# A conv-sequence layer: the last 33 frequencies turned through a DRAM scratch, token loads moved to GpSimd, one evacuation moved

**Profiler page.** The page is one execution under the profiler, slowest core; times in us unless marked ns, Lnnn a source line. Parts: engine busy times, 40 slices in busy tenths (PEclk is TensorE's granted clock), DMA queues, the critical chain, the costliest instruction groups (busy, mean ns, idle before and its releaser), DMA issues.

```text
span 687.7 us, 13708 instructions; the slowest of 8 cores (682.5 to 687.7 us)
## 1 busy us (share of the span) xinstructions
PE 616.3 (90%) x4768; PEld 589.3 (86%) x4768; DVE 458.9 (67%) x1008; ACT 450.5 (66%) x977; POOL 408.7 (59%) x469
## 2 busy tenths in 40 slices
PE   0289898999899999999889999999899999699697
PEld 0239898899889999899889999899889999699587
DVE  6283475768775577678765577588765577578675
ACT  7145776678766766688766666588766666388443
POOL 1032499656375599566375699466375699366264
PEclk9997999999999999999999999999999999899799
DMA  8848700110077700100087600100186100000023
GB/s 195 195 127 135 170 1 2 43 31 2 1 227 221 207 2 1 49 25 1 18 248 209 182 2 1 50 23 2 41 267 204 61 0 2 0 1 1 1 109 135
DMA packets 40252, 54.93 MB, mean 80 GB/s; under 512 B 17766, under 2 KB 29760, under 8 KB 39728
## 3 DMA queue, kind: packets, MB, share of 16 engines
q1 hardware_dynamic: 40064, 51.16, 26.7%
q10 hardware_dynamic: 120, 2.89, 2.0%
HBM read 37.11 MB, written 16.93 MB: 79 GB/s over the span
## 4 chain that ended last, share of the span: by engine, by line
PE 72%; DMA 9%; DVE 7%; POOL 6%; issue 3%; ACT 2%; SPq 1%; DVEq 0%; POOLq 0%; ACTq 0%
PE ps L934 9%; PE ps L785 8%; PE ps L860 6%; PE ps L861 5%; PE ps L862 5%; PE ps L822 5%; PE ps L827 4%; PE ps L823 4%; PE ps L824 4%; PE ps L845 4%; POOL x L514 4%; DMA G<-in_bi_dram 4%; DMA out_dram<-turn 4%; PE ps L909 3%; PE ps L808 3%
## 5 line engine op out<-in xcount | busy, mean ns | idle before, releaser
L514 POOL TENSOR_TENSOR x<-x,turn 100x322 f32<-100x322 f32 x128 | 158.8, 1264 | 20.7 <-DVE turn L1219 19.9
L493 POOL TENSOR_TENSOR gates<-G,gates 64x256 fp32r<-64x256 f32 x168 | 119.9, 714 | 85.2 <-ACT gates L605 78.2
L540 POOL TENSOR_TENSOR parts<-turn,parts 128x400 fp32r<-128x400 f32 (+1 forms) x84 | 85.6, 1020 | 66.7 <-ACT parts L694 65.6
L1219 DVE TENSOR_TENSOR turn<-ps,turn 100x322 f32<-100x322 f32 x128 | 63.2, 494 | 63.7 <-ACT turn L614 63.4
L614 ACT ACTIVATE turn<-ps 100x322 f32<-100x322 f32 x128 | 56.3, 441 | 68.1 <-PE ps L827 67.9
L860 PE MATMUL ps<-gates,parts 128*100 128x256 f32 x324 | 96.4, 298 | 3.1 <-DVE parts L1237 1.7
L861 PE MATMUL ps<-gates,parts 128*100 128x256 f32 x324 | 92.1, 284 | 0.0
L862 PE MATMUL ps<-gates,parts 128*100 128x256 f32 x324 | 91.7, 283 | 0.0
L822 PE MATMUL ps<-Wh,parts 128*100 128x322 f32 x256 | 83.4, 326 | 2.9 <-DVE parts L1209 2.1
L1304 DVE TENSOR_TENSOR turn<-ps,w1c 128x400 f32<-128x400 f32 (+1 forms) x84 | 46.9, 558 | 51.6 <-PE ps L909 48.2
L694 ACT ACTIVATE parts<-turn 128x400 fp32r<-128x400 f32 (+1 forms) x84 | 44.2, 526 | 56.5 <-DVE turn L1304 56.1
(11 more groups left out here) (152 smaller groups left out, 1550.8 us busy)
## 6 DMA issues: line engine op xcount, KB each, us to landing
out_dram<-turn SPq DMA_DIRECT2D x80, 200.0 KB, 2.9
xring<-in_xc_dram SPq DMA_DIRECT2D x30, 400.0 KB, 5.5
x<-in_xt_dram SPq DMA_DIRECT2D x60, 192.0 KB
x<-in_xt_dram ACTq DMA_DIRECT2D x1, 2712.0 KB
toep<-kdram SPq DMA_DIRECT2D x8, 224.0 KB, 6.8
xring<-in_xc_dram SPq DMA_DIRECT2D x7, 200.0 KB, 6.6
G<-in_xc_dram SPq DMA_DIRECT2D x1, 1400.0 KB, 11.5
turn<-in_xc_dram SPq DMA_DIRECT2D x1, 1250.0 KB, 14.0
```

Of the source, the lines that this page charges most:

```text
L493: pool.tensor_tensor(gates[r, GL + at:GL + at + n, r], G[r, GP * g:GP * g + n, :], gates[r, GH + at:GH + at + n, r].bitcast(F32), ALU.subt ...
L514: pool.tensor_tensor(dst, dst, glu[s % 2][0:TK].rearrange("p c f -> p f c"), ALU.add).then_inc(residual_added, 1)
L540: pool.tensor_tensor(vl[:, g % VSLOTS, 0:n, :], vw[:, g % 2, 0:n, :], vh[:, g % VSLOTS, 0:n, :].bitcast(F32), ALU.subtract).then_inc(v_low ...
```

**Starting point.**

- median of 3 runs: 691.43 us
- profiled execution, its own time: 689.59 us
- span of its slowest core (core 4): 687.7 us
- PE busy: 616.3 us (90%)
- DVE, ACT, POOL busy: 458.9, 450.5, 408.7 us
- PE matmul groups L808 (transposes of the last 33): 33.9 us, 256 of them
- POOL L502 (low part of the last 33), 64 of them: 30.7 us
- ACT L623 and L624 (high parts of the last 33), 64 each: 20.3 and 20.2 us
- PE's first wait: for the last weights (in_bi_dram): 30.5 us
- HBM read, written: 37.11 MB, 16.93 MB

**Computes.**

```python
b, c, f, t = x.shape                       # 8, 64, 161, 400
u = x.transpose(0, 3, 1, 2).reshape(b * t, c, f)
y = _s4d(u, ...)                           # below
x = y.reshape(b, t, c, f).transpose(0, 2, 3, 1) + x
g = jax.nn.sigmoid(_conv2d(_layernorm(x, w0, b0), Wg, bg, 0))
x = _conv2d(x, Wi, bi, 0)
y = _conv2d(_layernorm(x * g, w1, b1), Wc, bc, 1)      # 3 taps along f

# _s4d: a causal convolution of length 64 along the channels for each frequency (by FFT),
# plus u * Dskip, then
y = jax.nn.gelu(y, approximate=False)
y = jnp.einsum('ch,bhl->bcl', Wout, y) + bout[None, :, None]   # 161 -> 322 frequencies
y = y[:, :H] * jax.nn.sigmoid(y[:, H:])
```

**Patch.** The last 33 frequencies (groups 16 to 20) are now convolved first, with the Toeplitz block as the stationary operand, so that they come out with channels on the partitions. Gelu goes there, ScalarE makes one high copy and GpSimd one low part for each of the 5 groups of a chunk; SyncE stores high, low and high again into a DRAM scratch `zdram` laid out by frequency, and loads it back, 112 rows (33 high, 33 low, 33 high, ones) by 4 channels at a time, into 4 slots. ScalarE copies each into `zrT` as before, from SBUF in place of PSUM. The transposes L808, the copies L623 and L624 and the 64 small differences L502 are gone. The order of SyncE's queue is new; the x loads are one group each. The token loads of later chunks are issued by GpSimd, two groups in one DMA. The late tokens of chunk 0 are loaded once all weights have landed. The last group's evacuation in a chunk is moved into the next chunk's mixing.

```diff
-XUNITS = [(0, 2), (2, 2), (4, 2), (6, 1)]
+XUNITS = [(i, 1) for i in range(XSLOTS)]
...
-TOKEN_PARTS = NG
+TOKEN_PARTS = -(-NG // 2)
...
+KR_LOADED = 112
+RSLOTS = 4
+FIRST_REST = H0 // (2 * GP)
+REST_UNITS = NG - FIRST_REST
+RING_UNITS = REST_UNITS - 1
+UNIT_GROUPS = list(range(FIRST_REST, NG)) + list(range(FIRST_REST))
+REST_HIGHS_AT = 6
+BLOCKS_AT = 14
...
-TOEP_AT = [0, GP] + [KPAIRS * k for k in range(1, NKCH)] + [PAIRS]
-TOEP_PARTS = list(zip(TOEP_AT, TOEP_AT[1:]))
+LAG_ORDER = [4, 5, 0, 1, 2, 3]
+TOEP_PARTS = [(64, 70), (70, 81), (0, 14), (14, 28), (28, 42), (42, 56), (56, 64)]
...
+        zrest = sb("zrest", [P, LG * TK])
+        rest_rows = [a.rearrange("p (l t) -> p l t", l=LG)
+                     for a in (zrest[:, :], turn[:, OEND + 2 * GP * TK:OEND + 3 * GP * TK],
+                               turn[:, GP * TK:2 * GP * TK], turn[:, 2 * GP * TK:3 * GP * TK])]
+        at = C * H0
+        rest_z, rest_h, rest_l = [], [], []
+        for u in range(REST_UNITS):
+            n = pairs_of(FIRST_REST + u)
+            rest_z.append(zt[:, at:at + n * TK].rearrange("p (n t) -> p n t", n=n))
+            at += n * TK
+            if u < RING_UNITS:
+                rest_h.append(groups_in(4 + u % 2, 1)[:, 0])
+                rest_l.append(groups_in(6 + u % 2, 1)[:, 0])
...
+        zdram = nc.dram_tensor("zdram", [KR_LOADED, C, TK], F32, kind="Internal").ap()
...
-            def load_tokens(j, g):
-
-                f0, f1 = 2 * GP * g, min(F, 2 * GP * (g + 1))
-                sp.wait_ge(v_transposed, NG * (j - 1) + g + 1)
-                for r0, r1 in zip(TOKEN_ROWS, TOKEN_ROWS[1:]):
-                    sp.dma_start(x1[r0:r1, f0:f1, :], xt[j, r0:r1, f0:f1, :]).then_inc(tokens_in, 16)
+                    sp.wait_ge(s4d_done, NG * j + at + n - XSLOTS)
+                sp.dma_start(xring[:, slot, 0:pairs_of(g), :], xc[j, :, GP * g:GP * g + pairs_of(g), :]).then_inc(x_in[u], 16)
+
+            def store_rest(j, u):
+
+                if u == 0 and j:
+                    for s in range(RSLOTS):
+                        sp.wait_ge(rest_in[s], 16 * (NLG // RSLOTS) * j)
+                g = FIRST_REST + u
+                stored_by = rest_stored[u % 2 if u < RING_UNITS else 2]
+                for kind, src, ready in ((0, rest_h, rest_highs_ready), (1, rest_l, rest_lows_ready), (2, rest_h, rest_highs_ready)):
+                    sp.wait_ge(ready, REST_UNITS * j + u + 1)
+                    for h in range(2 if freqs_of(g) > 1 else 1):
+                        row = HR * kind + 2 * GP * u + h
+                        sp.dma_start(bass.AP(zdram.tensor, row * C * TK, [[TK, C], [2 * C * TK, pairs_of(g)], [1, TK]]),
+                                     src[u][C * h:C * h + C].bitcast(F32)).then_inc(stored_by, 16)
+
+            def load_rest(j, i):
+
+                if j == 0 and i == 0:
+                    sp.wait_ge(rest_ones_stored, 16)
+                if i == 0:
+                    for s in range(2):
+                        sp.wait_ge(rest_stored[s], ring_stores(j + 1, 0))
+                    sp.wait_ge(rest_stored[2], 16 * 3 * (j + 1))
+                if i >= RSLOTS:
+                    sp.wait_ge(rest_evacuated, NLG * j + i - RSLOTS + 1)
+                elif j:
+                    sp.wait_ge(rest_evacuated, NLG * j)
+                elif i:
+                    sp.wait_ge(s4d_done, NG)
+                if i in (2, 3):
+                    sp.wait_ge(out_stored[i - 1], stored(j, 0))
+                sp.dma_start(rest_rows[i % RSLOTS][0:KR_LOADED], zdram[:, LG * i:LG * i + LG, :])\
+                  .then_inc(rest_in[i % RSLOTS], 16)
...
+            store_rest(0, 0)
+            store_rest(0, 1)
...
             sp.wait_ge(gate_rows_stored, 32)
             for r0, r1 in zip(TOKEN_ROWS, TOKEN_ROWS[1:]):
                 sp.dma_start(x1[r0:r1, 0:F_EARLY, :], xt[0, r0:r1, 0:F_EARLY, :]).then_inc(first_tokens_in, 16)
+            for u in range(2, REST_UNITS):
+                store_rest(0, u)
...
@@ -435,9 +508,19 @@
                 if more:
                     for u in range(len(XUNITS)):
                         load_x(j + 1, 0, u)
+                for i in range(2 if j else 0, NLG):
+                    load_rest(j, i)
+                if more:
+                    store_rest(j + 1, 0)
+                    store_rest(j + 1, 1)
                     for u in range(len(XUNITS) - 1):
                         load_x(j + 1, 1, u)
+                    for u in range(2, REST_UNITS):
+                        store_rest(j + 1, u)
                 for step in range(NG + 3):
+                    if more and step == BLOCKS_AT:
+                        load_rest(j + 1, 0)
+                        load_rest(j + 1, 1)
                     if more and step == 1:
                         load_x(j + 1, 1, len(XUNITS) - 1)
                     for u, (slot, n) in enumerate(XUNITS):
@@ -446,8 +529,6 @@
                             load_x(j + 1, 2, u)
                     if step >= 3:
                         store(j, step - 3)
-                    if more and step < NG:
-                        load_tokens(j + 1, step)
 
             for s in range(OSLOTS):
                 sp.wait_ge(out_stored[s], stored(NCHUNK, 0))
@@ -477,12 +558,22 @@
             pool.memset(Rg[:, :], 0.0).then_inc(rank_rows_cleared, 1)
             step(pool.memset(Lsrc[:, :], 0.0))
             step(pool.memset(Lsrc[:, WIN + K_ONE:WIN + K_ONE + 3], 1.0))
...
+            def rest_low(j, u):
+
+                pool.wait_ge(rest_highs_ready, REST_UNITS * j + u + 1)
+                pool.tensor_tensor(rest_l[u], rest_z[u], rest_h[u].bitcast(F32), ALU.subtract).then_inc(rest_lows_ready, 1)
...
-                def low(i):
-
-                    pool.wait_ge(rest_highs_ready, NLG * j + i + 1)
-                    pool.tensor_tensor(zr[0:TK, (i + 1) % 2, :, HR:2 * HR], z[0:TK, LG * i:LG * i + LG, H0:F],
-                                       zr[0:TK, (i + 1) % 2, :, 0:HR], ALU.subtract).then_inc(rest_lows_ready, 1)
...
+                            if not tail and g == REST_HIGHS_AT + 2:
+                                rest_low(j + 1, 2)
+                                rest_low(j + 1, 3)
                     pool.wait_ge(norm_step_done, LN * j + at + 2)
                     pool.tensor_tensor(std[0:TK, :], var_n[0:TK, :], half[0:TK, :], ALU.pow).then_inc(root_ready, 1)
+                    if not tail:
+                        for u in (REST_UNITS - 1,) if at else (0, 1):
+                            rest_low(j + 1, u)
 
 
                 for g in range(NG):
                     n = pairs_of(g)
+                    if g == 0 and not tail:
+                        for s in range(2):
+                            pool.wait_ge(rest_stored[s], ring_stores(j + 2, 0))
                     pool.wait_ge(v_high_ready, NG * j + g + 1)
                     pool.tensor_tensor(vl[:, g % VSLOTS, 0:n, :], vw[:, g % 2, 0:n, :],
                                        vh[:, g % VSLOTS, 0:n, :].bitcast(F32), ALU.subtract).then_inc(v_low_ready, 1)
+                    if not tail and (g % 2 or g == NG - 1):
+                        f0, f1 = 2 * GP * (g - g % 2), min(F, 2 * GP * (g + 1))
+                        pool.wait_ge(v_transposed, NG * j + g + 1)
+                        pool.dma_start(x1[0:TK, f0:f1, :], xt[j + 1, :, f0:f1, :]).then_inc(tokens_in, 16)
                     if not tail and g in GATE_AT:
                         gate_low(j + 1, GATE_AT.index(g))
...
-            for r0, r1 in zip(TOKEN_ROWS, TOKEN_ROWS[1:]):
-                act.dma_start(x1[r0:r1, F_EARLY:F, :], xt[0, r0:r1, F_EARLY:F, :]).then_inc(first_tokens_in, 16)
-
             act.wait_ge(zero_set, 1)
             for h in range(2):
                 r, other = slice(C * h, C * h + C), slice(C - C * h, 2 * C - C * h)
                 act.activation(toep[r, :, other], zero[r, :].unsqueeze(2).to_broadcast([C, PAIRS, C]),
                                ACT.Copy).then_inc(blocks_cleared, 1)
             act.activation(toep[C:, PAIRS - 1, C:], zero[C:, :].to_broadcast([C, C]), ACT.Copy).then_inc(blocks_cleared, 1)
+
+            act.wait_ge(weights_in, 16 * 7)
+            for r0, r1 in zip(TOKEN_ROWS, TOKEN_ROWS[1:]):
+                act.dma_start(x1[r0:r1, F_EARLY:F, :], xt[0, r0:r1, F_EARLY:F, :]).then_inc(first_tokens_in, 16)
 
...
+                if u < REST_UNITS:
+                    if j:
+                        act.wait_ge(rest_lows_ready, REST_UNITS * j)
+                    act.activation(rest_z[u], ps[:, conv_bank(j, u), 0:TK * pairs_of(g)].rearrange("p (n t) -> p n t", t=TK),
+                                   ACT.Gelu).then_inc(gelu_done, 1)
+                else:
+                    act.activation(z[0:TK, :, 2 * GP * g:2 * GP * g + nf],
+                                   ps[0:TK, conv_bank(j, u), 0:C * nf].rearrange("p (h l) -> p l h", h=nf),
+                                   ACT.Gelu).then_inc(gelu_done, 1)
+
+            def rest_high(j, u):
+
```

(165 more changed lines are left out.)

20 lines of the change are left out of this document (7 added, 13 removed).

**Forecast.** The prediction took TensorE to bound the mixing, with GpSimd nearly as tight after the change. Its terms, mixing, convolution, boundaries, weights and round trip, summed as 691.4 - 19 - 2.5 - 3 - 6 + 14 = 675 us, range 662 to 688.

**Outcome.** Slower: a run takes 5.4% more time than it did.

The changed kernel takes 736.74 us (median of 4 runs, 727.76 to 756.65), against 691.26 us before; 675 us had been predicted. The ratio, 1.0542 of the time before with an interval of 1.0446 to 1.0638, goes by undisturbed runs alone (724.62 to 734.28 us; 756.65 us, with one half of the chip at a lower clock, and 739.19 us are left out), so the change costs some 37 us and not the 45 us between the medians. The profiled execution took 734.28 us, its slowest core spans 732.2 us.

The account below looks back on a forecast made before the run.

Parts of the forecast that it names:

- the round trip: Start of chunk 0: 2.5 MB stored in 400-byte pieces, then x loads and first scratch load, delay first mixing about 14 us.
- The mixing's gain: Mixing on TensorE: without the transposes a step falls from 3.11 to 2.8 us, about 19 us over 64 steps.
- the size of the start: Start of the kernel, called the doubtful part: 6 us gained by undelayed weights, against about 14 us lost to the round trip.
- the earlier weights: Start of chunk 0: late tokens (2.8 MB) no longer delay the weights, counted as 6 us of gain.
- The narrower convolution matmuls: Convolution of the last 17 pairs: moving 100 columns in place of 128 may give 2 to 3 us over four chunks.
- The boundaries: Three chunk boundaries: moved evacuation frees some 3 us each, scratch load behind x loads takes most back; 3 us gained in all.
- The way to a slower kernel: First steps of every chunk: half-rate small transfers hold up scratch loads some 10 us, giving 698 us; slower by over 0.5%: 0.09.

**Why the prediction was wrong.**

**The forecast was 675 us, 16 us faster; the median came out at 737 us, and by the ratio the change costs 37 us.** The main cause is the round trip through DRAM in chunk 0. With chunk 0's stores left out, its loads reading data that was ready and the first four of them issued ahead of the next chunk's x loads, and everything else of the change kept, the kernel took 698.3 us: 1.011 of the time before instead of 1.054, some 30 of the 37 us. The first matmul on the last 33 frequencies came at 81.0 us against 116.0 (76.5 before the change).

**The mixing's gain was right where nothing disturbed it.** I took the step to fall from 3.11 us to 2.8 us once the transposes were gone, 19 us in all. The step fell to 2.73 us in an undisturbed mixing, and the last chunk's mixing from 47.6 to 43.2 us; four times 4.4 is 18 us. The first chunk's mixing gained 4.8 us, but in the second and third the waits at the boundaries took the gain back and more.

**The step that failed was the size of the start: +14 us for the round trip, -6 us for the earlier weights, 8 us in sum. It measured 39.5 us in the profiled execution.** I had named the 2.5 MB and their small pieces, but priced them as one transfer at about the rate that DMA had in the trace before (144 to 198 GB/s would be 13 to 17 us). Three things were missing.

- Pieces of 400 bytes. With the stores made in pieces of 1,600 bytes, same bytes and same number of transfers, the kernel took 710.5 us, and the median store of the start landed in 3.3 us instead of 9.7. The hardware queue's packets fell from 72,936 to 54,504 and their time from 39.9% of 732.2 us to 30.8% of 709.7 us on 16 engines; the difference, 73.6 us on 16 engines for 18,432 packets, is an estimate of 64 ns for each packet saved. The Trainium skill, "DMA: Bandwidth & Descriptors", section "Specifications", asks for at least 512 bytes in a transfer for the line rate and says that below it the engine reads, modifies and writes. The trace agrees on the rate: from 75 to 100 us DMA moved 113 GB/s at a share of 1.02 with the small pieces and 185 GB/s at 0.68 with the wide ones, though other transfers lie in these stretches too. It doesn't show the reading: the HBM reads of both kernels are 48.58 MB.
- A chain, not a transfer. The high copies of the third and fourth group of the last 33 frequencies need the buffers of the first two, so they wait until those stores have landed (ScalarE stands 11.9 us there and the Gelu behind it too); then come the gate rows of the setup (10.04 us to landing), the tokens, the other stores (11.96 us for the last), and the load (5.12 us). In chunks 1 to 3 the chain runs behind the gating; in chunk 0 nothing hides it.
- The issuing. SyncE takes 0.6 us or more for each of chunk 0's 27 stores, 21 us in all, and all of them lie in that chain. With the wide pieces it was still 17.7 us: no store's landing was left in the chain, and the first scratch load was issued at 96.7 us, behind the stores and seven x loads.

**The earlier weights gave almost nothing.** I counted 6 us for loading chunk 0's late tokens after the weights. With the smaller parts of the change alone (late tokens, token loads on GpSimd, the moved evacuation) TensorE's first wait fell from 30.5 to 13.5 us, but the first store of the convolution's lags then took 18.9 us to land while the x and token loads were under way, and the convolution began 1.1 us sooner. The whole of those parts gave 688.7 us against 689.7, no difference. My reason, that the same bytes must still pass, was right and should have been taken to its end.

**The narrower convolution matmuls gave nothing.** I counted 2 to 3 us for 100 columns in place of 128, from no row. Sixteen of them in a row took 1.92 us after the change and 1.91 us before it:

```profile
284.82 1.91 PE L785 MATMUL ps<-toep,xring 128*100 128x128 f32 x16
```

```profile
324.07 1.92 PE L896 MATMUL ps<-xring,toep 128*128 128x100 f32 x16
```

**The boundaries were mis-sized too, the wrong way.** I set the evacuation freed at each of the three chunk boundaries (3 us) against scratch loads queued behind x loads and kept a gain of 3 us in all. The third scratch load of the chunk made ScalarE wait 7.1 us at the first boundary and 4.9 us at the second. From the final stage's first transposes to the next mixing took 47.2, 48.7 and 45.5 us instead of 44.8, 45.6 and 44.7, and the mixings of chunks 1 and 2 took 51.6 and 51.3 us, 8 us more each than the undisturbed one. With those loads ahead of the x loads the two mixings took 46.8 and 45.0 us, but the total, 725.9 us, can't be told from the changed kernel's by its interval.

**The way to a slower kernel was named, in the wrong place and with a chance of 9%.** I had the slow small pieces hold up the first steps of every chunk by some 10 us and gave 698 us for it; four times 10 us on the forecast is 715 us, so the figure did not even follow. The scratch costs most in chunk 0, where no chunk before covers it. With chunk 0's round trip left out, wide pieces, and the scratch loads moved ahead of the x loads, the kernel took 682.0 us against 690.2. It mixes other numbers in chunk 0, so it shows what the turn through DRAM is worth when it is cheap, 1.2%, and not that a whole kernel gains: none was measured that did.

**What to carry to other kernels.**

A round trip through DRAM is priced as a chain (buffer free, issue of every store, landing, issue of the load, landing) and for the first chunk by itself, where no earlier work hides it; the saving in the steady state says nothing about that price. Count pieces and transfers as well as bytes: here stores that break into 400-byte runs took three times as long to land as the same stores in 1,600-byte runs (9.7 and 3.3 us), and 27 of them took the issuing queue 21 us. And a load that is needed at once doesn't belong behind prefetches in the same queue: ScalarE waited 7.1 us for it behind seven x loads, and 2.8 and 2.4 us for it and the next when they went first.

**What I had not expected of the hardware.**

After TensorE's standstill its clock was low. The stretch of the kernel after from 76 to 116 us, in which it was busy for 4.75 of 40 us (columns: stretch, length, busy time of TensorE, its weight loads, VectorE, ScalarE, GpSimd, clock, DMA share, GB/s):

```profile
76.00:116.00 40.00, 4.75 (x20) 3.68 (x20) 0.57 (x1) 6.76 (x15) 2.41 (x3) 0.52 1.05 135
```

The granted clock of 0.52 is close to the 1.2 GHz level, half of 2.4 GHz. The matmuls that follow, in the timeline of the kernel after:

```profile
119.04 0.47 PE L929 MATMUL ps<-Wh,parts 128*100 128x322 f32 x1
119.31 0.47 PE L932 MATMUL ps<-Wr,parts 101*100 101x322 f32 x1
...
122.11 0.31 PE L932 MATMUL ps<-Wr,parts 101*100 101x322 f32 x1
122.26 0.31 PE L927 MATMUL ps<-Wh,parts 128*100 128x322 f32 x1
```

Until 122 us they stand 0.27 us apart instead of 0.15, some 20 of them, which by an estimate from these two spacings adds about 2.5 us to the late start. After the wait of 5.0 us at the first boundary it is the same, for some 4 us:

```profile
283.96 0.56 PE L927 MATMUL ps<-Wh,parts 128*100 128x322 f32 x1 [5.00 <-DVE turn L1333]
284.32 0.47 PE L928 MATMUL ps<-Wl,parts 128*100 128x322 f32 x1
```

So a wait there costs more than its own length.
